# Graph network with nucleus attention: logits in row-half pairs, bisection arithmetic from ScalarE to GpSimd, one subtraction shared by two engines

**Profiler page.** How to read it: one execution, slowest core, us unless ns; L and a number is a source line. 1 busy time by engine, 2 the same in 40 slices (tenths; PEclk the granted TensorE clock), 3 DMA queues, 4 the chain that set the end, 5 groups by cost and what they waited for, 6 DMA issues and landing times. The chain is left out here.

```text
span 2653.6 us, 37194 instructions
## 1 busy us (share of the span) xinstructions
PE 2187.9 (82%) x9786; PEld 1401.5 (53%) x9786; DVE 2253.4 (85%) x7155; ACT 2029.7 (76%) x3095; POOL 353.5 (13%) x265
## 2 busy tenths in 40 slices
PE   3999477988888888888885888888888888888883
PEld 1555224665566556655652646555555655455552
DVE  6777658888878878888848999999999999999996
ACT  4443258898889888989818988988898899989840
POOL 1000220111001101110100112121212102121203
PEclk9999767999999999999985888898889889898996
DMA  6777210111011101110124010100001010101013
GB/s 229 290 275 255 79 39 16 45 44 42 26 44 44 41 28 44 43 39 31 43 81 141 14 36 18 36 19 22 33 18 36 19 36 19 36 18 35 18 50 126
DMA packets 61590, 166.31 MB, mean 63 GB/s; under 512 B 6189, under 2 KB 41131, under 8 KB 57771
## 3 DMA queue, kind: packets, MB, share of 16 engines
q1 hardware_dynamic: 61354, 163.72, 17.7%
HBM read 116.25 MB, written 47.45 MB: 62 GB/s over the span
## 5 line engine op out<-in xcount | busy, mean ns | idle before, releaser
L1312 PE MATMUL banks<-xa,pt 128*128 128x256 f32 x2704 | 675.0, 404 | 127.7 <-ACT pt L898 125.5
L1312 PEld LDWEIGHTS banks<-xa,pt 128*128 128x128 f32 x2704 | 533.2, 204 | 230.1 <-ACT pt L898 157.1
L1278 PE MATMUL banks<-keys,qs 64*128 64x512 f32 (+1 forms) x728 | 385.1, 683 | 121.2 <-DVE pb_all L1180 94.6
L1356 PE MATMUL banks<-region,at 128*128 128x512 f16 x2028 | 478.0, 398 | 0.0
L836 ACT ACTIVATE junk_a<-pb_all,minus_t 128x3327 f16<-128x3327 f32 x151 | 463.5, 3069 | 1.6
L846 ACT ACTIVATE junk_a<-pb_all,minus_t 128x3327 f16<-128x3327 f32 x151 | 462.8, 3065 | 1.8
L1356 PEld LDWEIGHTS banks<-region,at 128*128 128x128 f16 x2028 | 207.6, 102 | 253.6 <-issue 42.9
L1278 PEld LDWEIGHTS banks<-keys,qs 64*128 64x128 f32 x728 | 156.6, 224 | 339.1 <-issue 178.6
L1180 DVE TENSOR_SCALAR_CACHE_REDUCE pb_all<-banks 128x512 f32<-128x512 f32 (+1 forms) x364 | 225.4, 651 | 101.9 <-PE banks L1278 96.2
L898 ACT ACTIVATE pt<-banks 128x896 f32<-128x896 f32 x208 | 175.0, 861 | 117.2 <-PE banks L1304 102.7
L1304 PE MATMUL banks<-ident,pb_all 128*128 128x128 f32 x1352 | 193.1, 292 | 59.5 <-DVE target L987 41.3
(11 more groups left out here) (230 smaller groups left out, 3154.7 us busy)
## 6 DMA issues: line engine op xcount, KB each, us to landing
at<-adjT_d SPq DMA_DIRECT2D x52, 832.0 KB, 4.7
region<-in_adj_dram SPq DMA_DIRECT2D x25, 1663.5 KB, 8.0
adjT_d<-at SPq DMA_DIRECT2D x26, 832.0 KB, 3.9
fb_d<-fb_sb SPq DMA_DIRECT2D x26, 256.0 KB, 2.0
region<-fb_d SPq DMA_DIRECT2D x2, 3328.0 KB, 18.8
y_d<-y_sb SPq DMA_DIRECT2D x50, 128.0 KB, 1.7
x_d<-pb_all SPq DMA_DIRECT2D x1, 3328.0 KB, 10.4
xa_d<-xo_sb SPq DMA_DIRECT2D x26, 128.0 KB, 1.7
```

The lines of the kernel that those rows point to most:

```text
L1278: nc.tensor.matmul(bank[LOGIT_BANKS[c]][:, 0:w], qs[j.slot][row, :], keys[row, c0:c0 + w], start=True, stop=True)\
L1312: last = nc.tensor.matmul(bank[4][:, 0:D], pt[sl][:, t * P:(t + 1) * P], xa[:, t0 + t, :], start=(t0 + t == 0), stop=(t0 + t == T - 1))
L1356: last = nc.tensor.matmul(bank[5 + n][:, :], at[i.slot][:, t, :], mov, start=(t == 0), stop=(t == T - 1))
```

**Old kernel.**

| | value |
|---|---|
| median of 3 runs | 2653.51 us |
| the profiled execution | 2655.59 us, span 2653.6 us |
| busy: PE, DVE, ACT, POOL | 2187.9, 2253.4, 2029.7, 353.5 us |
| ACT, one Relu or Sign sum over 3327 columns (L836, L846) | 3.07 us |
| ACT in step 1, end of a Sign sum at 2020.23 us to the next large operation at 2022.18 us | 1.95 us of one-column work |
| PE, one logits matmul record (L1278), x728 for 52 tiles | 0.68 us, 385.1 us in all |
| DVE, one subtraction over 3327 columns (L1114) | 3.70 us |
| DVE from one tile's first logits copy to the next tile's, step 0 (823.0 and 860.6 us) | 37.6 us |
| ACT from one tile's exponentials to the next tile's, step 1 (1994.1 and 2039.4 us) | 45.3 us |

**Reference program.**

```python
def _adj_from_feats(Xa, W1, W2, W3):
    Q = Xa @ W1
    K = Xa @ W3
    logits = Q @ W2 @ K.T / TAU
    idx = jnp.argsort(-logits, axis=1)
    vals = jnp.take_along_axis(logits, idx, axis=1)
    csum = jnp.cumsum(jax.nn.softmax(vals, axis=1), axis=1)
    k_i = jnp.sum(csum < P_NUC, axis=1) + 1            # P_NUC = 0.9
    ranks = jnp.arange(logits.shape[1])[None, :]
    keep = ...                                         # the k_i largest of each row
    return jax.nn.softmax(jnp.where(keep, logits, -jnp.inf), axis=1)

for s in range(2):
    A = _adj_from_feats(Xa, W1, W2, W3)
    Xf, Xb, Xa = Rf @ Xf, Rb @ Xb, A @ Xa
    Z = Z + (Xf @ U1[s] + Xb @ U2[s] + Xa @ U3[s])
Y = X + Z                                              # then layernorm, gamma, beta
```

**Patch.**

- The keys are laid out so that the first 13 tiles stand on partitions 0 to 63 and the last 13 on partitions 64 to 127. The logits of a tile come in four pairs of matmuls, one on each half of the rows, into the two banks of a PSUM pair; DVE copies the first three pairs with one instruction of 2 x 512 columns each, and the last pair in two instructions. The queries are loaded to both halves.
- The body of each step is written out for all tiles; there is no loop.
- ACT makes only the Relu and Sign sums and the exponentials. GpSimd makes the target, and for each level the mass, the decision, the next point and its negative, in four or five dependent operations of one column.
- In step 0 ACT makes no level ahead for tile i+2; all sums of tile i+1 stand between the copies of tile i-1.
- In step 1 the subtraction p - below is shared: DVE replaces the late eight segments first, GpSimd subtracts columns 1664 to 3326, and DVE subtracts columns 0 to 1663 after the early eight segments.
- The addition of the identity to a tile of the adjacency matrix moves from body i-1 to body i on GpSimd.

```diff
-    EARLY_BISECTIONS = (1, 2)
+    EARLY_BISECTIONS = (0, 2)
+    LATE_SEGMENTS = SEGMENTS[1] // 2
+    LATE = LATE_SEGMENTS * ((N + 1) // SEGMENTS[1])
...
         def step_sweep(eng, body):
-            sweep(eng, -2, 3, (T - 8) // 6, T + 2, body, base=s * T, unroll=6)
+            for i in range(-2, T + 2):
+                body(Idx(0, i, s * T, 6))
...
+                def level(j, e):                     # GpSimd
...
+                    pool.wait_ge(S3("sums")[u], levels_before(s, j.t) + e + 1)
+                    ch.link(nc.gpsimd.tensor_scalar(o[:, 2:3], o[:, 1:2], float(WSUB if f < 0 else N), t, ALU.add, ALU.mult))
+                    if f < 0:
+                        m, enough = o[:, 3:4], o[:, 5:6]
+                        ch.link(nc.gpsimd.tensor_scalar(m, o[:, 2:3], -0.5, o[:, 0:1], ALU.mult, ALU.add))
+                    else:
+                        m, enough = mass[u][:, 2 + f:3 + f], targets[u][:, :]
+                        ch.link(nc.gpsimd.tensor_scalar(m, o[:, 2:3], 0.5, o[:, 0:1], ALU.mult, ALU.add))
+                    if g < BISECTIONS[s]:
+                        ch.link(nc.gpsimd.tensor_scalar(o[:, 4:5], m, enough, up - down, ALU.is_ge, ALU.mult))
+                        if g < 0:
+                            ch.link(nc.gpsimd.tensor_scalar(rough_t[u][:, e + 1:e + 2], o[:, 4:5], down, t, ALU.add, ALU.mult))
+                        else:
+                            ch.link(nc.gpsimd.tensor_scalar(thr[u][:, 2 + g:3 + g], o[:, 4:5], down, t, ALU.add, ALU.mult))
+                            if not last:
+                                ch.link(nc.gpsimd.tensor_scalar(minus_t[u][:, g:g + 1], thr[u][:, 2 + g:3 + g], -1.0, None, ALU.mult))
+                    pool.sem_inc(S3("point")[u], 1)
...
+                    for e in range(EARLY, SUB + ACT_BISECTIONS[s]):
+                        level(j, e)
+                    if not first:
+                        level(m, 0)
...
+                    if not first and i.inside(T):
+                        pool.wait_ge(S("below_late"), i.t + 1)
+                        late = pb[i.third][:, LATE:N]
+                        nc.gpsimd.tensor_tensor(late, late, below[:, LATE:N], ALU.subtract).then_inc(S("kept_late"), 1)
+                    if not first:
+                        level(m, 1)
...
+                def sums(j, n):                      # ScalarE
...
+                    if n == 0:
+                        act.wait_ge(S("exp"), j.n + 1)
+                    elif not second:
+                        act.wait_ge(S3("point")[u], before + e)
...
-                        for g in range(G):
+                        for g in [*range(LATE_SEGMENTS, G), *range(LATE_SEGMENTS)]:
...
-                        ch.add(nc.vector.tensor_tensor(p, p, below[:, 0:N], ALU.subtract))
+                        ch.add(nc.vector.tensor_tensor(p[:, 0:LATE], p[:, 0:LATE], below[:, 0:LATE], ALU.subtract))
...
-                        nc.tensor.matmul(bank[LOGIT_BANKS[c]][:, 0:w], qs[j.slot][row, :], keys[row, c0:c0 + w], start=True, stop=True)\
-                            .then_inc(S("logits_psum"), 1)
+                        for h in range(2):
+                            r = slice(h * DA, (h + 1) * DA)
+                            nc.tensor.matmul(pt_ps[c % 2][:, h * CW:h * CW + w], qs[j.slot][r, :], keys[r, s * HW + c0:s * HW + c0 + w],
+                                             start=True, stop=True).then_inc(S("logits_psum"), 1)
```

More of the change, by code:

```diff
@@ L59, in gnn_program @@
     CW = 512
-    LCH = [(c, min(CW, N - c)) for c in range(0, N, CW)]
+    HT = T // 2
+    HW = HT * P
+    LCH = [(c, min(CW, HW - c)) for c in range(0, HW, CW)]
     TCH = [(c, min(7, T - c)) for c in range(0, T, 7)]
     HCH = [(c, min(8, T - c)) for c in range(0, T, 8)]
-    NL, NT, NH = len(LCH), len(TCH), len(HCH)
+    NT, NH = len(TCH), len(HCH)
+    TAKES = [(q, 0, 2, w) for q, (c, w) in enumerate(LCH[:-1])] + [(len(LCH) - 1, 0, 1, LCH[-1][1]), (len(LCH) - 1, 1, 1, N - HW - LCH[-1][0])]
+    NL, NM = len(TAKES), 2 * len(LCH)
     RANGE = math.log(N / (1 - NUCLEUS)) + 0.01
@@ L83, in gnn_program, with levels_before @@
     MOST = max(ACT_BISECTIONS)
[L86 to L93, removed]
     FIRST_BISECTIONS = (1, 0)
-    HALVES = [halves(r, f) for r, f in zip(ROUGH, ACT_BISECTIONS)]
-    FIRST_HALVES = [halves(r, f) for r, f in zip(ROUGH, FIRST_BISECTIONS)]
-    ACT_LINKS = [h[-1] for h in HALVES]
+    LEVELS = [[r + f] + [r + a] * (T - 1) for r, f, a in zip(ROUGH, FIRST_BISECTIONS, ACT_BISECTIONS)]
+    def levels_before(q, t):
+        return sum(LEVELS[v][w] for v in range(q + 1) for w in range(t % 3, T if v < q else t, 3))
     fill = {}
+    LATE_SEGMENTS = SEGMENTS[1] // 2
+    LATE = LATE_SEGMENTS * ((N + 1) // SEGMENTS[1])
     FEW_ROUNDS = 8
@@ L104, in gnn_program @@
     TAKE = 6
-    LOGIT_BANKS = (2, 3, 0, 1, 2, 3, 0)
-    assert NL == len(LOGIT_BANKS)
+    assert T == 2 * HT and NT == len(LCH) == 4
     links = {}
@@ L160, in gnn_program @@
     w2_sb = early[0:DA, e0 + KD * (DA + P):e0 + KD * (DA + P) + DA]
-    GROUPS = [(t, min(4, T - t)) for t in range(0, T, 4)]
+    GROUPS = [(t, min(4, e - t)) for b, e in ((0, HT), (HT, T)) for t in range(b, e, 4)]
     q4 = [early[0:DA, (4 + u) * CW:(5 + u) * CW] for u in range(2)]
@@ L200, in gnn_program @@
     mass = [v[:, 1, :] for v in points]
-    target = sb("target", [P, 1], f32)
+    targets = [sb(f"target{u}", [P, 1], f32) for u in range(3)]
     nucleus_pad = sb("nucleus_pad", [P, 1], f32)
@@ L223, in gnn_program @@
     below_sum = sb("below_sum", [P, 1], f32)
-    log_t = [sb(f"log_t{u}", [P, MOST + max(ROUGH) + 1], f32) for u in range(3)]
     rough_t = [sb(f"rough_t{u}", [P, max(ROUGH)], f32) for u in range(3)]
-    rough_n = [sb(f"rough_n{u}", [P, max(ROUGH)], f32) for u in range(3)]
     minus_t = [sb(f"minus_t{u}", [P, MOST], f32) for u in range(3)]
-    n_t = [sb(f"n_t{u}", [P, MOST], f32) for u in range(3)]
-    over = [sb(f"over{u}", [P, 6], f32) for u in range(3)]
+    over = [sb(f"over{u}", [P, 8], f32) for u in range(3)]
     unsettled = sb("unsettled", [P, 1], f32)
@@ L243, in gnn_program, with key_tiles @@
     pt_ps = [pairs[1], pairs[0]]
+    def key_tiles(s, t, n):
+        h = t // HT
+        c = (s * HT + t - h * HT) * P
+        return keys[h * DA:(h + 1) * DA, c:c + n * P]
     def bank16(i):
@@ L681, in S2, with S3 @@
             return sem2(f"step_{name}")
+        def S3(name):
+            return [sem(f"step_{name}_{u}") for u in range(3)]
         def step_sweep(eng, body):
-            sweep(eng, -2, 3, (T - 8) // 6, T + 2, body, base=s * T, unroll=6)
+            for i in range(-2, T + 2):
+                body(Idx(0, i, s * T, 6))
         def after(eng, name, i, per=1, more=0):
@@ L781, in add_z, with goal @@
                     nc.gpsimd.tensor_tensor(y_sb[k.slot][:, :], z_sb, y_sb[k.slot][:, :], ALU.add).then_inc(S("y_sum"), 1)
+                def goal(j):
+                    u = j.third
+                    pool.wait_ge(S("exp"), j.n + 1)
+                    share = nucleus_pad[:, :] if j.t == T - 1 else NUCLEUS
+                    nc.gpsimd.tensor_scalar(targets[u][:, :], mass[u][:, 0:1], share, None, ALU.mult)
+                    ch.link(nc.gpsimd.tensor_scalar(over[u][:, 5:6], mass[u][:, 0:1], (NUCLEUS - 1.0) * WSUB / N, None, ALU.mult))
@@ new lines, in level @@
+                def level(j, e):
+                    if not j.inside(T) or e >= LEVELS[s][j.t]:
+                        return
+                    u, last, f = j.third, e == LEVELS[s][j.t] - 1, e - SUB
+                    if e == 0:
+                        goal(j)
+                    o, g = over[u], f + 1
+                    t = rough_t[u][:, e:e + 1] if f < 0 else thr[u][:, 2 + f:3 + f]
+                    up, down = math.exp(MOVES[s][e]), math.exp(-MOVES[s][e])
+                    pool.wait_ge(S3("sums")[u], levels_before(s, j.t) + e + 1)
[15 more added lines that the diff above has]
+                    pool.sem_inc(S3("point")[u], 1)
+                    if last:
+                        pool.sem_inc(S("p_ready"), 1)
@@ L809, in _, with exponentials @@
                 act.wait_ge(S("search_consts"), 1)
-                def bisect(j, n):
+                relus = Chain(act, "step_relu_sum", base=sum(sum(LEVELS[q]) for q in range(s)))
+                signs = {}
+                def exponentials(j):
                     u = j.third
[L814 to L823, removed]
-                    if n == 0:
[L825 to L836, removed]
-                    else:
[L838 to L865, removed]
@@ new lines, in exponentials @@
+                    p = pb[u][:, 0:N]
+                    act.wait_ge(S("negmax"), j.n + 1)
+                    nc.scalar.activation(p, p, ACT.Exp, bias=negmax[u][:, :], accum_out=mass[u][:, 0:1]).then_inc(S("exp"), 1)
+                def sums(j, n):
+                    e, second = n // 2, n % 2
+                    if e >= LEVELS[s][j.t]:
+                        return
```

(79 more changed lines are left out.)

75 lines of the change are left out of this document (40 added, 35 removed).

**Effect.** New time over old: 0.9713, so faster.

The changed kernel takes 2577.82 us (median of 4 runs, 2576.55 to 2578.0), the kernel before 2653.89 us beside it. The ratio is 0.9713, with a 95% interval of 0.9701 to 0.9725: 76 us faster. The forecast was 2548 us.

A forecast was written before the change was run, and what follows sets the result against it. The prediction took a loop across engines to bound the first step and a nearly full DVE the second. It summed 2653.5 - 68 - 39 = 2546 us, setup gaining about 1 us, and predicted 2548 us, range 2485 to 2610.

The forecast's parts named there:

- a loop across the engines: First diffusion step: no engine is full; DVE masking, PE transposing, ACT copying, PE multiplying and making logits set 37.6 us per tile.
- PE's 4.9 us wait for ScalarE's copy: First step: PE stood 4.91 us until ACT, in a later tile's early bisection, copied; the change clears that from ACT's path.
- the early level out of the way: First step: the early bisection of a later tile leaves ACT's path, helping bring 37.6 to 35 us per tile.
- 5 us less one-column work: First step: the change drops some 5 us of one-column ScalarE work per tile.
- the pairs: First step: logits paired on the two row halves, 7.4 us of PE per tile, expected to overlap in part.
- 68 us in all: First step's total gain: 35 us per tile, 26 x 2.6 = 68 us.
- ScalarE waits 2 us each time for a point: First step: ACT's 30 us plus two waits for GpSimd's levels, estimated at 2 us each, limit beside DVE's 33.5 us.
- the way to slower: DVE passes hold up GpSimd's levels; every point 4 us late gives 39 and 47 us per tile, about 2730 us; slower 0.07.
- most of the 1.8 us of the shared subtraction is lost: Second step: GpSimd and DVE exclude each other, GpSimd's columns cost 4.7 us, so DVE's half starts late.
- step 1 gains 1.5 us per tile: Second step, DVE busy 951 of 1000 us at 45.4 us per tile: 1.5 us less per tile, 39 us.
- 0.4 us for wider copies: Second step: DVE gives up 0.4 us by reading logits in wider pieces.
- 0.2 us for the target: Second step: DVE gives up 0.2 us for the target.

**Why the total fell within the range, and which steps failed.**

The main cause of the 76 us is the move of ScalarE's one-column work to GpSimd, and it acts in step 0. With this move alone (old order, no pairs, no shared subtraction; tiles written out and logits copied in wider pieces) step 0 fell from 914.7 to 856.7 us, while with the new order and the written-out tiles alone the kernel took 2652.5 us against 2653.7 us, and with order, pairs and wider copies but without the move 2672.3 us. In the old order ScalarE's way from the exponentials to the first copy of transposes, a part of the loop that sets the tile time, became 2.5 us shorter by the move, and the tile 2.4 us. When six useless one-column operations per level were given back to ScalarE in step 0, on top of the changed kernel with unpaired logits (2575.2 us), it took 2656.9 us: 1.5 us more in every turn by the load itself, and 3.2 us more in every second turn because a point came late.

- Forecast: a loop across the engines, not one full engine, sets step 0, and the new order breaks it at PE's 4.9 us wait for ScalarE's copy. The first half is right. The loop of the kernel before closes through ScalarE: its exponentials wait 1.93 us for DVE's maximum, its early level and its copies follow, PE waits 4.91 us for the copy, and DVE 2.1 us for the logits. The new order breaks this loop, and PE's wait went to 0.25 us with the order alone. The step that failed is that this brings time: another loop, which the forecast did not have, closes after nearly the same time. It runs through ScalarE's copy of the first transposes, six sums, exponentials and copy for z, then z and the next transposes on PE. ScalarE is in it for 32.7 of 37.8 us.
- Forecast: the early level out of the way, 5 us less one-column work and the pairs bring step 0 from 37.6 to 35 us per tile, 68 us in all. Step 0 gave 53 us, 2.1 us per tile in the mean over the 25 intervals and not 2.6. The sum was near, but its parts were not: ScalarE's 5.6 us of one-column work, less 2.7 us in which it now waits for points, makes up most of the 3.5 us by which its turn, one round of that loop, shortened when the pairs were undone (37.8 to 34.3 us); the order counts only when the move is made (16 us); the pairs cost 21 us in step 0. With the pairs undone step 0 took 840.8 us, 74 us less than before. That the total for step 0 came near is partly luck, since terms with the wrong sign and size made it up.
- Forecast: ScalarE waits 2 us each time for a point, the next value to test, which GpSimd now makes. With the pairs undone they were 1.2 and 1.5 us. With pairs most turns of ScalarE are as long (34.0 to 34.8 us against 34.3 us), but in seven of 22 a point falls under a DVE pass: in one such turn a 0.29 us operation took 3.75 us, and ScalarE waited 4.6 us. These turns take 37.2 to 38.6 us. The forecast had this mechanism, but only as the way to slower, and took it to hit either all tiles or none.
- Forecast: most of the 1.8 us of the shared subtraction is lost, since GpSimd and DVE exclude each other. That mechanism is right: DVE's half of 1664 columns took 3.6 us in the mean where the whole took 3.7 us, and with the subtraction put back whole on DVE the kernel took 2580.4 against 2577.8 us. GpSimd's half took 3.7 us, where 4.7 us were forecast. The page "SBUF — State Buffer" of the Trainium skill, section "Who interferes with whom", has the port pair that the two share as an exclusive lock, whose loser waits fully; the 3.92 us half and the 3.75 us column agree.
- Forecast: step 1 gains 1.5 us per tile, 39 us. It gained 15 us, 0.6 us per tile. The term that was mis-sized is the subtraction: the forecast's 1.8 us for the half, 0.4 us for wider copies and 0.2 us for the target are 2.4 us, so its 1.5 us still counts 0.9 us of the share as won, although it calls most of it lost. Measured, the share gave 0.1 us of DVE's time per tile (40.7 to 39.7 us in eleven tiles), and step 1 took 1084.7 us without it and 1085.9 us with it. The wider copies gave 0.2 us per tile (46.5 to 44.2 us in eleven tiles). A smaller term was left out: GpSimd's additions of 256 columns, which the kernel before has too, now come later and hold the verifying passes and a one-column operation before them, 0.9 us per tile, where they held two other small operations before, 0.65 us. ScalarE's 9 us per tile bought nothing there: DVE is busy 939 of 1000 us.

**What to carry to other kernels.**

Before crediting a reorder that removes a visible wait, follow the loop one whole turn: if the engine waited for has no pause over the turn, the wait only moves, and what counts is the work of that engine inside the loop. Here one-column operations of 0.2 to 0.4 us were 5.6 us of a 37.8 us turn. And before taking the mean over tiles, look at single turns: seven long ones of 22, 3.3 us longer or more, account for all that the paired logits cost in step 0. The page "Perfetto Trace Analysis" of the Trainium skill, section "Optimizing Scalar/DVE Operations", warns that work moved between VectorE and GpSimd may not help because of the lock; that agrees with the shared subtraction (2.6 us), while work moved from ScalarE to GpSimd did help (58 us of step 0 with this move alone), as long as VectorE's long two-input passes don't fall on it.

**What the runs showed that was not expected.**

Making PE faster off the loop made the kernel slower. With the new order and without the move, the paired logits took the kernel from 2652.5 to 2672.3 us: in one tile PE waited 3.59 us before the z products, the granted clock over them was 0.51 (the 1.2 GHz level), and they took 5.46 us instead of 2.83 us inside ScalarE's loop. The turns of that loop grew from 37.8 us to between 39.1 and 40.7 us.

The same pairs cost 21 us in step 0 of the changed kernel and gave 13 us in step 1. In step 0 that is phase: with pairs GpSimd's work on a point falls under one of VectorE's passes, and ScalarE waits over 4 us for it, in seven of 22 turns; without them in none once the pipeline has filled. In step 1 it is VectorE's wait for logits, which the pairs took from 40.7 to 0.8 us; part of that they paid back, as VectorE's half of the shared subtraction took 3.6 us with pairs and 2.75 us without. With unpaired logits the share was worth 19 us, with paired ones at most 2.6 us. That two matmuls on different halves of the rows overlap was itself visible: the logits took 217.4 us of PE with pairs, 395.8 us in the same kernel without them, and 385.1 us before the change. The page "TensorEngine Tiling (Array Packing)" of the Trainium skill, section "Key Properties", says that different tiles can run their loads and matmuls in parallel, and the trace agrees.
